# Edge aggregation of a graph layer: another order up to block 0, nine rounds in place of eight, and page loads shared by two queues

### What does this kernel compute?

```python
def _L0_gnn_ref(h_V, h_E, edge_idx, ...):          # 6250 nodes x 128, 200000 edges x 256
    src_idx = edge_idx[0]
    m = jax.nn.relu(h_E @ W1_w.T + W1_b)            # 256 -> 128
    m = jax.nn.relu(m @ W2_w.T + W2_b)              # 128 -> 128
    m = m @ W3_w.T + W3_b
    dh = jax.ops.segment_sum(m, src_idx, num_segments=h_V.shape[0]) / SCALE
    h = _layernorm(h_V + dh, ln1_g, ln1_b)
    dh2 = jax.nn.relu(h @ d1_w.T + d1_b) @ d2_w.T + d2_b
    return _layernorm(h + dh2, ln2_g, ln2_b)
# reference: x = layernorm(x + _L0_gnn_ref(x, edge_attr_256, stack([src, dst]), ...))
```

### What does the change do?

Three things change together. (1) In the start, fewer histogram blocks and constants come before the layout of round 0, and VectorE takes the results of blocks 0 to 2 ahead of the work on page slots and on later ids. (2) The blocks are cut into nine rounds with other sizes; pages are spread at no more than 3.75 per block, pages wait 10 blocks and not 12 after a round's end, there are 20 page slots, the number of pages of a round is 2n+48 and not 2n+50 (1214 in all), and the makers of the 0/1 matrices in the tail are shared out otherwise. (3) In every round, every second group of four page loads is issued by ScalarE, in its program behind the matrices of the block step, for the step after. In the node part the last group does only its one real bucket.

```diff
-ROUNDS = (16, 40, 65, 75, 70, 50, 40, 35)
+ROUNDS = (12, 24, 60, 85, 67, 50, 40, 31, 22)
-ROUND_PAGES = [n * BLOCK // PAGE + -(-BUCKETS // 2) * 2 for n in ROUNDS]
+ROUND_PAGES = [(n * BLOCK + BUCKETS * (PAGE - 1)) // PAGE // 2 * 2 for n in ROUNDS]
-HIST_SLOTS = 6
-PAGE_SLOTS = 18
+HIST_SLOTS = 8
+PAGE_SLOTS = 20
-SETTLE = 12
+SETTLE = 10
-FULL_PACE = 3.6
+FULL_PACE = 3.75
+LATER_IDS = {0: (ROUNDS[0], FIRST[3]), 6: (FIRST[3], 200), 7: (200, 300), 8: (300, BLOCKS)}
+EARLY_LAYER1 = {1: -4, 2: -2}
+EARLY_LAYER2 = {0: -4, 1: -2, 2: 0}
+EARLY_TAKE = {0: -3, 1: -1, 2: 1}
+LAST_MAKERS = (BY_POOL, BY_ACT, BY_DVE, BY_POOL, BY_ACT, BY_DVE, BY_POOL, BY_ACT)
 def maker(q):
     if q >= FIRST_PAGE[LAST]:
-        return (BY_ACT, BY_DVE, BY_POOL)[q % 3]
+        return LAST_MAKERS[q % len(LAST_MAKERS)]
+    if q >= BEFORE_TAIL:
+        return (BY_ACT, BY_DVE)[q % 2]
     return BY_DVE if page_round(q) >= DVE_HELPS_FROM and q % 4 == 3 else BY_ACT
+
+def loader(q):
+    return BY_ACT if (q - FIRST_PAGE[page_round(q)]) // 4 % 2 == 1 else BY_SP
...
+        def load_page(eng, kind, q, starts, first):
...
+            if j % 4 == 0:
+                count = min(4, ROUND_PAGES[r] - j)
+                _, found = nc.values_load_multi_w_load_instructions(...)
+                until(eng, page_summed, min(q + 4, FIRST_PAGE[r + 1]) - PAGE_SLOTS)
+            eng.dma_start(page_in[q % PAGE_SLOTS], ...).then_inc(page_ready[q % PAGE_SLOTS], 16)
...
             # SyncE
                 for q in PAGES_AT.get(i + LOAD_LEAD, []):
-                    load_page(q)
+                    if loader(q) == BY_SP:
+                        load_page(sp, SP, q, page_starts, q in FIRST_PAGE)
...
             # ScalarE
                 for q in PAGES_AT.get(i + PLACE_LEAD, []):
                     if maker(q) == BY_ACT:
                         make_hot_place(q)
+                for q in PAGES_AT.get(i + PLACE_LEAD + 1, []):
+                    if loader(q) == BY_ACT:
+                        load_page(act, ACTIVATION, q, page_starts, q in FIRST_LOAD_BY_ACT)
...
             # VectorE, start
             make_hot(0)
+            make_hot(1)
+            make_bias()
+            lay_out(0)
             for i in range(-RANK_LEAD, ITERATIONS):
-                if i == 0:
-                    dve.wait_ge(src_in[1], 16)
-                    work_out_ids(FIRST_IDS, BLOCKS)
...
+                for b, early in EARLY_TAKE.items():
+                    if early == i:
+                        set_place(b)
+                        take_h2(b)
```

More of the change, by code:

```diff
@@ L12 @@
 SP = mybir.EngineType.SP
+ACTIVATION = mybir.EngineType.Activation
 P = 128
@@ L48 @@
 assert PAGE == 1 << PAGE_SHIFT
-ROUNDS = (16, 40, 65, 75, 70, 50, 40, 35)
+ROUNDS = (12, 24, 60, 85, 67, 50, 40, 31, 22)
 assert sum(ROUNDS) == BLOCKS
 FIRST = [sum(ROUNDS[:r]) for r in range(len(ROUNDS) + 1)]
-ROUND_PAGES = [n * BLOCK // PAGE + -(-BUCKETS // 2) * 2 for n in ROUNDS]
+ROUND_PAGES = [(n * BLOCK + BUCKETS * (PAGE - 1)) // PAGE // 2 * 2 for n in ROUNDS]
+assert all(g + 1 > (n * BLOCK + BUCKETS * (PAGE - 1)) // PAGE for g, n in zip(ROUND_PAGES, ROUNDS))
 SLOT_COLS = 2
@@ L74 @@
 DVE_HELPS_FROM = 3
-FULL_PACE = 3.6
+FULL_PACE = 3.75
 BE2_FROM = FIRST[-4] + 20
+LATER_IDS = {0: (ROUNDS[0], FIRST[3]), 6: (FIRST[3], 200), 7: (200, 300), 8: (300, BLOCKS)}
+EARLY_LAYER1 = {1: -4, 2: -2}
+EARLY_LAYER2 = {0: -4, 1: -2, 2: 0}
+EARLY_TAKE = {0: -3, 1: -1, 2: 1}
+SLOTS_FROM = 0
+LATE_BIAS = 9
 RANK_LEAD = 4
@@ L98, in round_of @@
     return next(r for r in range(len(ROUNDS)) if block < FIRST[r + 1])
-BY_ACT, BY_DVE, BY_POOL = range(3)
+BY_ACT, BY_DVE, BY_POOL, BY_SP = range(4)
+LAST_MAKERS = (BY_POOL, BY_ACT, BY_DVE, BY_POOL, BY_ACT, BY_DVE, BY_POOL, BY_ACT)
 def maker(q):
     if q >= FIRST_PAGE[LAST]:
-        return (BY_ACT, BY_DVE, BY_POOL)[q % 3]
+        return LAST_MAKERS[q % len(LAST_MAKERS)]
+    if q >= BEFORE_TAIL:
+        return (BY_ACT, BY_DVE)[q % 2]
     return BY_DVE if page_round(q) >= DVE_HELPS_FROM and q % 4 == 3 else BY_ACT
+def loader(q):
+    return BY_ACT if (q - FIRST_PAGE[page_round(q)]) // 4 % 2 == 1 else BY_SP
 def made(by, q):
@@ L133, in merged @@
     return at
-HIST_AT = merged(*(spread(range(FIRST[r + 1], FIRST[r + 2]), FIRST[r], FIRST[r + 1] - HIST_MARGIN)
-                   for r in range(len(ROUNDS) - 1)))
+HIST_AT = merged(spread(range(FIRST[1], FIRST[2]), SLOTS_FROM + 1, FIRST[1] - RANK_LEAD - 3),
+                 *(spread(range(FIRST[r + 1], FIRST[r + 2]), FIRST[r], FIRST[r + 1] - HIST_MARGIN)
+                   for r in range(1, len(ROUNDS) - 1)))
 TAIL_PAGES = 4
@@ L142, with paced_pages @@
 TAIL = BLOCKS + 2
[L143 to L148, removed]
+def paced_pages():
+    at, q, credit = {}, 0, 0.0
+    for i in range(TAIL):
+        written = [r for r in range(LAST) if FIRST[r + 1] + SETTLE <= i]
+        if written:
+            r = written[-1]
+            end = FIRST_PAGE[r + 1]
+            credit += min(FULL_PACE, (end - q) / max(FIRST[r + 2] + SETTLE - i, 1))
+            count = min(int(credit / 2 + 1e-6) * 2, end - q)
+            credit -= count
+            if count:
+                at[i] = list(range(q, q + count))
+            q += count
+    q_tail = q
+    for k, q in enumerate(range(q_tail, PAGES, TAIL_PAGES)):
+        at[TAIL + k] = list(range(q, min(q + TAIL_PAGES, PAGES)))
+    return at, q_tail
+PAGES_AT, BEFORE_TAIL = paced_pages()
+assert BEFORE_TAIL <= FIRST_PAGE[LAST]
+FIRST_LOAD_BY_ACT = [next(q for q in range(f, PAGES) if loader(q) == BY_ACT) for f in FIRST_PAGE[:-1]]
 ITERATIONS = max(PAGES_AT) + 2
@@ L152 @@
                    for r in range(len(ROUNDS))))
+assert all(r > 0 or i > SLOTS_FROM for i in PADS_AT for r, c in PADS_AT[i])
 assert [q for i in sorted(PAGES_AT) for q in PAGES_AT[i]] == list(range(PAGES))
@@ L329, in build @@
         consts_made = sem("consts_made")
+        iota_made = sem("iota_made")
         dve_step = sem("dve_step")
@@ L396, in build, with columns @@
         X_DMAS = -(-GROUPS // X_GROUPS)
-        DVE_CONSTS = 8
-        POOL_CONSTS = 6
+        EARLY_CONSTS, RANK_CONSTS, DVE_CONSTS = 4, 6, 11
+        POOL_CONSTS = 5
+        def columns(s):
+            return min(TPB, BUCKETS - s.n * TPB)
         def last(s):
@@ L411, in third_input @@
             apart(eng)
-            op.tensor_tensor(y[2][q], scaled2[:], xb[:, s.n * TPB:(s.n + 1) * TPB, :], ALU.add).then_inc(y_made[2][q], 1)
+            op.tensor_tensor(y[2][q][:, 0:n], scaled2[:, 0:n], xb[:, s.n * TPB:s.n * TPB + n, :], ALU.add).then_inc(y_made[2][q], 1)
+        def load_page(eng, kind, q, starts, first):
+            r = page_round(q)
+            j = q - FIRST_PAGE[r]
+            if first:
+                until(eng, slots_made, r + 1)
+                for b in range(max(FIRST[r + 1] - ROW_SLOTS, 0), FIRST[r + 1]):
+                    used(eng, scattered, b, 16 * TPB)
+                eng.wait_ge(pads_in[r], 16 * (BUCKETS + 1))
+            if j % 4 == 0:
+                count = min(4, ROUND_PAGES[r] - j)
+                _, found = nc.values_load_multi_w_load_instructions(
+                    slot_from_i[r % SLOT_RINGS][0:1, j:j + count], engines=[kind], min_val=0, max_val=BUFFER_ROWS[r] - PAGE,
+                    skip_runtime_bounds_check_because="a page lies before the last bucket's gap")
+                starts.update({q + k: start for k, start in enumerate(found)})
+                until(eng, page_summed, min(q + 4, FIRST_PAGE[r + 1]) - PAGE_SLOTS)
+            eng.dma_start(page_in[q % PAGE_SLOTS],
+                          buffers[r][bass.ds(starts.pop(q), PAGE), :].rearrange("(p t) f -> p t f", t=PAGE_TILES)
+                          ).then_inc(page_ready[q % PAGE_SLOTS], 16)
         block = ctx.enter_context(nc.Block())
@@ L441, in _ @@
             page_starts = {}
[L443 to L460, removed]
             def load_node_weights():
@@ L474, in _ @@
             sp.wait_ge(zeros_made, 1)
-            for r in range(len(ROUNDS)):
-                zero_page(r)
             x_from = FIRST[LAST - 2]
             for i in range(ITERATIONS):
+                if i in FIRST[:-1]:
+                    zero_page(FIRST.index(i))
                 for r, c in PADS_AT.get(i, []):
@@ L586, in _ @@
             nc.scalar.activation(first_root[:], eps[:], ACT.Sqrt)
-            act.wait_ge(dve_consts, DVE_CONSTS)
+            until(act, dve_consts, EARLY_CONSTS)
             nc.scalar.mul(node_sums[:], one[:, 0:1].unsqueeze(2).to_broadcast([P, CPP, SUMMED]), 0.0).then_inc(sums_zeroed, 1)
             act.wait_ge(weights_in, 16 * WEIGHTS)
+            page_starts = {}
             for i in range(-2, ITERATIONS):
+                if i == FIRST[1]:
+                    until(act, dve_consts, DVE_CONSTS)
                 if i + 2 < BLOCKS:
@@ L630, in normalize @@
                 after(act, [scaled1_made, scaled2_made][k] if k < 2 else stored, s.ahead(-2), 1 if k < 2 else 16)
-                for t in range(TPB):
+                for t in range(columns(s)):
```

(87 more changed lines are left out.)

51 lines of the change are left out of this document (30 added, 21 removed).

### Where does the old version spend its time?

How to read it: one execution, slowest core, us unless ns; L and a number is a source line. 1 busy time by engine, 2 the same in 40 slices (tenths; PEclk the granted TensorE clock), 3 DMA queues, 4 the chain that set the end, 5 groups by cost and what they waited for, 6 DMA issues and landing times.

```text
span 2281.8 us, 47800 instructions
## 1 busy us (share of the span) xinstructions
PE 1941.4 (85%) x11355; PEld 1418.3 (62%) x11355; DVE 1466.6 (64%) x5385; ACT 1409.9 (62%) x3452; POOL 1616.9 (71%) x1697
## 2 busy tenths in 40 slices
PE   7678887878888888888888889889999889888896
PEld 3345565656556566656666666667677667667675
DVE  7556565556555556555666666677777676656795
ACT  2125655655566566656555656667677677787597
POOL 3777777777777777777777777777777767756243
PEclk9999999999999999999999999999999999999998
DMA  8678877887687887878888879989899889977201
GB/s 265 212 228 245 240 227 230 238 235 221 212 242 234 232 252 237 240 214 256 248 254 250 262 241 305 286 266 284 263 300 305 272 251 311 293 221 208 68 25 38
DMA packets 338179, 536.68 MB, mean 235 GB/s; under 512 B 57136, under 2 KB 259888, under 8 KB 337904
## 3 DMA queue, kind: packets, MB, share of 16 engines
q1 hardware_dynamic: 232128, 224.90, 33.4%
q10 hardware_dynamic: 55728, 202.92, 31.5%
q0 software_dynamic: 50048, 105.80, 13.0%
HBM read 370.22 MB, written 163.18 MB: 234 GB/s over the span
## 4 chain that ended last, share of the span: by engine, by line
PE 24%; DMA 23%; POOL 22%; issue 16%; DVE 11%; ACT 1%; DVEq 1%; SPq 0%; ACTq 0%; POOLq 0%
DMA bucket_rows<-rows_sb,dest 22%; POOL bucket_rows L524 22%; PE sum_ps L707 10%; PE h_ps L683 7%; PE h_ps L692 4%; DVE rows_sb L955 2%; DVE dest L906 1%; DVE rows_sb L911 1%; DVE stats L1013 1%; PE h_ps L779 1%; DMA pages_sb<-bucket_rows 1%; PE h_ps L770 1%; DVE node_sums L935 1%; DVE hist_hot L824 1%; DVE chosen L902 1%
## 5 line engine op out<-in xcount | busy, mean ns | idle before, releaser
L524 POOL DMA_INDIRECT bucket_rows<-rows_sb,dest x1564 | 1521.6, 973 | 516.5 <-issue 415.0
L707 PE MATMUL sum_ps<-pages_sb,places_sb 128*128 128x130 f32 x4728 | 714.7, 287 | 74.0 <-DVE node_sums L935 54.1
L683 PE MATMUL h_ps<-edge_in,weights_sb 128*128 128x512 f32 x1564 | 765.8, 613 | 0.2 <-DMA edge_in<-edges_t 0.2
L563 ACT ACTIVATE h<-h_ps,weights_sb 128x512 f32<-128x512 f32 x391 | 268.6, 687 | 777.1 <-PE h_ps L683 774.9
L707 PEld LDWEIGHTS sum_ps<-pages_sb,places_sb 128*128 128x128 f32 x4728 | 625.8, 197 | 189.8 <-issue 186.8
L574 ACT ACTIVATE apart_sq<-iota_p,pages_sb 128x128 f32<-128x128 f32 x1870 | 635.5, 388 | 20.0 <-DMA pages_sb<-bucket_rows 17.0
L935 DVE TENSOR_TENSOR node_sums<-node_sums,sum_ps 128x130 f32 x1182 | 338.9, 287 | 243.9 <-PE sum_ps L707 215.1
L578 ACT ACTIVATE places_sb<-apart_sq,one 128x256 f32<-128x256 f32 x935 | 474.9, 508 | 30.4
L906 DVE TENSOR_REDUCE dest<-chosen 128x4 int32<-128x196 f32 x391 | 139.5, 357 | 515.9 <-DMA bucket_rows<-rows_sb,dest 509.7
L692 PE MATMUL h_ps<-weights_sb,h 128*128 128x128 f32 x3128 | 439.2, 286 | 33.7 <-DVE rows_sb L955 32.2
L692 PEld LDWEIGHTS h_ps<-weights_sb,h 128*128 128x128 f32 x3128 | 402.7, 201 | 47.3 <-ACT h L563 28.5
(11 more groups left out here) (103 smaller groups left out, 907.2 us busy)
## 6 DMA issues: line engine op xcount, KB each, us to landing
edge_in<-edges_t ACTq DMA_DIRECT2D x387, 512.0 KB
pages_sb<-bucket_rows SPq DMA_DIRECT2D x1182, 132.0 KB
bucket_rows<-zeros SPq DMA_DIRECT2D x400, 132.0 KB
bucket_rows<-rows_sb,dest POOLq DMA_INDIRECT x1564
x_sb<-x SPq DMA_DIRECT2D x6, 512.0 KB, 5.8
edge_in<-edges_t SPq DMA_DIRECT2D x4, 512.0 KB
out<-places_sb SPq DMA_DIRECT2D x7, 256.0 KB, 2.0
out<-normed SPq DMA_DIRECT2D x6, 256.0 KB, 2.0
```

Source lines behind the costliest of these rows:

```text
L524: pool.indirect_dma_start(buffers[round_of(b)], bass.IndirectOffsetOnAxis(ap=dest[b % ROW_SLOTS][:, t:t + 1], axis=0), edge_rows[b % ROW_S ...
L563: nc.scalar.activation(h1[b % 2][:], h1_ps[b % 2][:], ACT.Relu, bias=b1_sb[:, 0:1]).then_inc(h1_ready, 1)
L683: mm = nc.tensor.matmul(h1_ps[b % 2][:], w1_sb[:, k, :], edge_in[b % SLOTS][:, k, :], start=(k == 0), stop=(k == KC - 1))
L707: mm = nc.tensor.matmul(page_ps(q), hot_place[q % PLACE_SLOTS][:, t, :], page_in[q % PAGE_SLOTS][:, t, 0:SUMMED], start=(t == 0), stop=(t ...
```

### How fast was the old version?

| what | value |
|---|---|
| median time | 2283.01 us |
| the profiled execution, its time / its span | 2283.51 us / 2281.8 us |
| busy: PE, PEld, DVE, ACT, POOL | 85%, 62%, 64%, 62%, 71% |
| DMA: bytes, mean rate | 536.68 MB, 235 GB/s |
| start of the first / the last scatter instruction | 32.2 us / 2040.2 us |
| ACT busy, and DMA share, in 1400 to 1800 us | 287.29 us of 400, 0.94 |
| ACT busy, PE busy in 2020 to 2060 us | 38.83 us, 31.74 us of 40 |
| ACT busy, PE busy in 2060 to 2100 us | 28.96 us, 36.09 us of 40 |

### What happened to the run time?

New time over old: 1.1535, so slower.

The changed kernel took 2634.9 us, the median of five runs (2614.12 to 2644.96); the kernel before took 2284.27 us beside it. The ratio is 1.1535, 95% interval 1.1503 to 1.1568: 350 us slower.

The account below looks back on a forecast made before the run. GpSimd's scatters were taken to bound the blocks: 2283 us, less 17 (start) and 3 (last node group), plus 33 (ScalarE in the stream) and 25 (tail), about 2321, set to 2312 us for possible overlap; range 2243 to 2365 us.

Parts of the forecast that it names:

- The side: Whole kernel: slower than before, chance 0.56, against 0.36 for faster and 0.08 for no change.
- GpSimd's issue of scatters: Stream: 0.96 us plus 0.30 us issue per scatter, 5.04 us per block, 1971 of 2008 us; only its start moves.
- The start: Before the first scatter: it comes near 15 us instead of 32.16 us, 17 us gained, all on the path.
- The shorter last node group: Node part: the shorter last group gives 2 or 3 us more.
- ScalarE's budget in the stream: From the fifth round: 0.8 us left per eight pages, less than the page wait; 0.3 us per block, 33 us lost.
- The tail: Page sums at the end: ScalarE needs 0.8 to 1.0 us per page, 162 pages take about 140 us, 25 us lost.
- The gain of about 20 us: Tail: without ScalarE's loads, the page sums would gain some 20 us instead of losing 25.
- the 3.5 us: Landing time of a page ScalarE asked for one step earlier: about 3.5 us, 2.6 passed; more when DMA is loaded.
- nearly full: ScalarE from the fifth round: some 8.0 of 10.8 us per eight pages, plus loads of 2.5 us, leaving 0.8 us.

### Why was the prediction wrong?

The forecast was 2312 us, 29 us slower, in a range from 2243 to 2365 us; the kernel took 2634.9. The side was right; of the size of the loss, 29 us were forecast and 350 us measured.

- *GpSimd's issue of scatters, 5.04 us per block, sets the stream, and more rounds do not shorten it.* Right for the kernel before and for the change with all its page loads on SyncE: there the stream, from the first scatter to the last, took 1997.6 us, 10 us less than before. Not for the changed kernel, where it took 2298.9 us: in 1400 to 1800 us a block took 6.7 us, as GpSimd waited for rows.
- *The start: first scatter at about 15 us, 17 us gained.* Right: 15.0 us for 32.2.
- *The shorter last node group: 2 or 3 us.* Mis-sized: the node part went from 147.0 to 140.4 us.
- *ScalarE's budget in the stream: 0.3 us per block over 110 blocks, 33 us lost.* This is the step that failed. It counted ScalarE's time and its own wait for its own pages, and put the wait of VectorE for the pages that ScalarE loads at nothing, without a reason. That wait came to 522.4 us, and without it, when VectorE made only pages that SyncE loads, the stream was 187 us shorter. In all the stream lost 291 us, and not over the last 110 blocks: the scatters kept their pace up to 900 us (626 from 100 us on, 628 before), and the slowing begins about where VectorE begins to help, 200 blocks from the end. The cost of the issuing itself was less than reckoned: with 600 small transfers issued by ScalarE at the same places, but every page loaded by SyncE, the stream was 5 us longer than without them.
- *The tail: a page takes 0.8 to 1.0 us and 25 us are lost.* The price per page was right at its upper end: behind the last scatter 164 pages took 158.1 us, 0.96 us each, where the sum had used 0.86 (140 us for 162 pages). Mis-sized is the loss: 63.5 us. Some 24 us of that are ScalarE's issuing (91.4 us with all loads on SyncE, 115.2 us with the small transfers beside them, for which ScalarE itself stood 15.5 us there), and 43 us the lateness of its pages (from 115.2 to 158.1 us). The gain of about 20 us that the prediction gave the tail without ScalarE's loads did not come: with SyncE alone this stage took 91.4 us for 94.6.
- *What was left out.* That VectorE, from the fourth round's pages on, makes every fourth matrix, and so waits for pages too, in the same fixed program that ranks the blocks and takes their results. SyncE asked for a page four steps ahead of its use. ScalarE asks three steps ahead by the schedule, but behind all its other work of the step, and its step begins only when TensorE has done layer 1. In a stall at 1504 to 1511 us VectorE reached its matrix two microseconds before the load was issued, and the page was usable 4.3 us after the issue, not the 3.5 us that a transfer in the tail had suggested.

The main cause of the measured outcome: ScalarE's page loads come too late for those who use them. VectorE's matrices waited 522.4 us for pages in place of 3.9, ScalarE's 315.4 us in place of 17.0. With all page loads on SyncE the kernel took 2248.7 us; with ScalarE issuing as many small transfers that no matrix needed, 2271.9 us; so about 23 us are the issuing, and 363 us the lateness. Moving the same loads ahead of ScalarE's matrices in the step gave 2393.5 us, giving VectorE only pages that SyncE loads 2446.9 us, both together 2279.0 us. The same loads alone in the old kernel gave 2613.3 us, in one run, where that kernel takes 2280.3: the new rounds are not needed for the loss. Late edges are not the cause either: TensorE's layer 1 waited 0.0 us in the changed kernel.

That the waits reach the stream through a ring is argued from the order of the programs and fits the waits, but no run isolates it: VectorE's next places are what TensorE's ranking waits for (TensorE waited 125.8 us for them, and 5.5 us with all loads on SyncE), behind the ranking comes layer 1 of a later block, behind that ScalarE's relu, its matrices, its loads, and behind these the page that VectorE waits for. In such a ring every late landing delays the next turn, whatever the engines' busy shares are. It fits this that in 1400 to 1800 us ScalarE was busy for 220 us, against 287 us before, in the very stretch in which it was thought to be nearly full.

The Trainium skill, in "DMA: Bandwidth & Descriptors", section "Issuing engines are not separate DMA queues", says that transfers started by different engines run on the same 16 DMA engines, and that starting them on several "will only save the time on the sequencer it takes to initiate the DMA". The runs agree that there was little to save: SyncE needs about 0.63 us for a page load (12.01 us for 19), and only in the tail is that near TensorE's 0.56 us per page. By that rule sharing the loads would have been about neutral; it cost 386 us, 363 us of them because the data came late, which depends on where in a program the loads were put. The Trainium skill, in "DMA: Bandwidth & Descriptors", section "Anatomy of one DMA — SWDGE (gpsimd) path", says that a wait on a semaphore is done by the issuing sequencer ahead of dispatch; the trace fits this for ScalarE's loads, which come in order behind what stands ahead of them: in one step a wait of 4.11 us for layer 1 ended at 1501.81 us, three matrices followed, and the page loads were issued at 1505.84 us.

### What carries over to other kernels?

A transfer that is issued from a compute engine's program is asked for when that program gets there: write down when the issue really happens (all waits and work ahead of it in the step) and when its first user, on any engine, needs the data, and keep at least a landing time under load between them (4.3 and 4.95 us in the two cases read here). Sum up not only the issuer's time but ask of every engine that reads the tile what else stands behind its wait; here the costly wait was that of an engine which issued nothing. Here sharing never paid: the best kernel with shared loads took 2279.0 us, with all of them on SyncE it took 2248.7 us. If loads must be shared, put them at the head of the step and keep their data away from the engine whose program feeds the bottleneck; either alone left 2393.5 or 2446.9 us.

### What did the runs show of the hardware?

- A page of 132 KB issued by ScalarE was usable 4.3 us after its issue in the changed kernel and 4.95 us in the one where VectorE makes SyncE's pages, in stalls at about 1500 us (DMA share 0.76 and 0.84 in 1400 to 1800 us); one in the tail of the kernel before was 3.49 us on the chain that ended last. These times include whatever stood in the queues ahead of them.
- ScalarE's queue issued two such loads in 0.83 us, while SyncE needed 12.01 us for 19; their bare instructions are about as long (in the tail of the changed kernel 0.340 us on ScalarE and 0.333 us on SyncE in the median).
- TensorE's granted clock was lower where it waited for the others: 0.88 of full speed in 1400 to 1800 us against 0.99 before, a mean over its two levels, 2.4 and 1.2 GHz. The mean layer 1 matmul took 663 ns for 613, and all of them were busy for 838.0 us in place of 765.8. With all loads on SyncE, where the waits are gone, the clock was 0.98 in that stretch, so the lower clock comes with the waits; how much it adds to the loss is not separated.
